# Rebuilding the prologue and the first unit of a decoder layer: first rotation on VectorE, loads and weights in parts, slot inner products straight from PSUM

### Which function is being tuned?

```python
q = rope(heads(x @ Wq.T));  k = rope(heads(x @ Wk.T));  v = heads(x @ Wv.T);  g = x @ Wg.T
s = heads(clip(x @ Ws1.T @ Ws2.T + bs2, -32, 32))      # 64 slots a head; the inner width of Ws1 is 16
es = exp(s);  enz = 1 / cumsum(es, axis=time)
A  = where(causal, q @ k.T * DK**-0.5, 0)
qv = softmax(enz * (A @ es), axis=-1)
o  = where(causal, (qv * enz) @ es.T, 0) @ v
out = (rmsnorm(o) * g_norm * silu(g)) @ Wo.T
```

### Which lines change?

Six things are done, all in the prologue and the first unit but the last.

- Loads: cos and sin come ahead of the weights of v and g, those come in two halves, and x of batch 1 comes ahead of x of batches 2 and 3.
- The first rotation of q leaves ScalarE and GpSimd: VectorE multiplies the swapped halves by sin out of PSUM and subtracts.
- The weights of v and g of the first pair are split by halves, each with its own semaphore.
- The inner slot products of batches 0 and 1 are not copied to SBUF in full: ScalarE writes the rounded high part from PSUM, and VectorE subtracts it from PSUM.
- The inner products of batch 1 and of batches 2 and 3 move from behind the first scores into the first step, which has a body of its own on each engine; the low part for batches 2 and 3 is made on GpSimd at the end of its first step.
- The low part of a later pair's slot weights is made on VectorE at the end of the step with b = 2, no more at the start of the step with b = 3.

`S1_CHUNKS` gives the PSUM bank and the columns of each chunk of s1.

```diff
...
+        s1_raw = mneg[:, 0, :]
...
-        S1_CHUNKS = ((6, slice(0, T)), (6, slice(T, 2 * T)), (7, slice(2 * T, 4 * T)))
+        S1_CHUNKS = ((6, slice(0, T)), (7, slice(T, 2 * T)), (6, slice(2 * T, 4 * T)))
...
-                sp.dma_start(raw_tiles[:, :, W_VG], by_tile[:, :, W_VG]).then_inc(ld_wv0, 16)
-                sp.dma_start(wraw[:, W_S:W_END], w_pairs[0][:, W_S:W_END]).then_inc(ld_wv0, 16)
-                sp.dma_start(con[:, :], consts).then_inc(ld_con, 16)
-                sp.dma_start(xraw[:, :, T:B * T], x_feat[:, :, T:B * T]).then_inc(ld_xr, 16)
+                sp.dma_start(con[:, C_COS:C_TRI], consts[:, C_COS:C_TRI]).then_inc(ld_cos, 16)
+                for k in range(KT):
+                    sp.dma_start(raw_tiles[:, k, W_VG], by_tile[:, k, W_VG]).then_inc(ld_wv0[k], 16)
+                sp.dma_start(wraw[:, W_S:W_END], w_pairs[0][:, W_S:W_END]).then_inc(ld_ws0, 16)
+                sp.dma_start(con[:, C_TRI:C_END], consts[:, C_TRI:C_END]).then_inc(ld_con, 16)
+                sp.dma_start(xraw[:, :, T:2 * T], x_feat[:, :, T:2 * T]).then_inc(ld_x1, 16)
+                sp.dma_start(xraw[:, :, 2 * T:B * T], x_feat[:, :, 2 * T:B * T]).then_inc(ld_xr, 16)
...
+                    for k in range(KT):
+                        if n == 0 and k == 1:
+                            pe.wait_ge(wv1_ok, 1)
+                        mm = passes(ps_vg[:, tt, :], [(xh[:, k, t], xl[:, k, t], wh[:, k, W_VG], wl[:, k, W_VG])], k == 0, k == KT - 1)
+                    mm.then_inc(pe_vg, 1)
...
                 def slots(n):
-                    pe.wait_ge(ac_swq, n + 1)
+                    if n == 0:
+                        pe.wait_ge(ve_qsin, 2)
+                    else:
+                        pe.wait_ge(ac_swq, n)
...
                 def scores(u):
-                    pe.wait_ge(po_qr, u + 1)
+                    if u == 0:
+                        pe.wait_ge(ve_qr, 1)
+                    else:
+                        pe.wait_ge(po_qr, u)
...
-                pe.wait_ge(x_ok, 1)
+                pe.wait_ge(x0_ok, 1)
                 project_q(0)
                 project_k(0)
                 pe.wait_ge(ws1_ok, 1)
                 slot_inner(0)
-
-                pe.wait_ge(ld_con, 16)
                 for tt in range(TT):
                     project_vg(0, tt)
                 pe.wait_ge(s1_ok, 2)
                 slots(0)
                 scores(0)
-
-                pe.wait_ge(x_ok, 2)
-                pe.wait_ge(s1_full, 1)
-                slot_inner(1)
-                slot_inner(2)
...
+                def first_step():
+
+                    pe.wait_ge(x1_ok, 1)
+                    project_q(1)
+                    slot_scores(0)
+                    carried_state(0)
+                    project_k(1)
+                    slot_inner(1)
+                    turn_scores(0)
+                    project_vg(1, 0)
+                    pe.wait_ge(s1_ok, 4)
+                    slots(1)
+                    turn_probs(0)
+                    project_vg(1, 1)
+                    token_weights(0)
+                    pe.wait_ge(s1_hi, 2)
+                    carried_outputs(0)
+                    pe.wait_ge(xr_ok, 1)
+                    slot_inner(2)
+                    outputs(0)
...
-                def inner_full(c):
+                def inner_high(c):
 
                     bank, t = S1_CHUNKS[c]
                     act.wait_ge(s1_mm, c + 1)
-                    act.activation(s1_raw[:, t], ps[:, bank, 0:t.stop - t.start], ACT.Identity,
-                                   bias=con[:, C_ONECOL:C_ONECOL + 1]).then_inc(s1_full, 1)
+                    act.activation(s1[:, t], ps[:, bank, 0:t.stop - t.start], ACT.Identity,
+                                   bias=con[:, C_ONECOL:C_ONECOL + 1]).then_inc(s1_hi, 1)
 
                 act.wait_ge(ld_wq0, 16)
                 copy(wh[:, :, W_Q], raw_tiles[:, :, W_Q]).then_inc(wq_hi, 1)
                 split_k(0)
                 act.wait_ge(ld_ws1, 16)
                 copy(ws1h, ws1_raw).then_inc(ws1_hi, 1)
-                act.wait_ge(ld_wv0, 32)
-                split_vg(0)
+                act.wait_ge(ld_wv0[0], 16)
+                copy(wh[:, 0, W_VG], raw_tiles[:, 0, W_VG]).then_inc(wv_hi, 1)
+                act.wait_ge(ld_wv0[1], 16)
+                copy(wh[:, 1, W_VG], raw_tiles[:, 1, W_VG]).then_inc(wv1_hi, 1)
                 split_ws2(0)
-                swap_q(0)
+                act.wait_ge(ld_x1, 16)
+                copy(xh[:, :, T:2 * T], xraw[:, :, T:2 * T]).then_inc(x1_hi, 1)
+                act.wait_ge(ld_con, 16)
+                inner_high(0)
                 swap_k(0)
-                act.wait_ge(ld_con, 16)
-                inner_full(0)
-                act.wait_ge(s1_full, 1)
-                copy(s1[:, 0:T], s1_raw[:, 0:T]).then_inc(s1_cp, 1)
-                act.wait_ge(ld_xr, 16)
-                copy(xh[:, :, T:B * T], xraw[:, :, T:B * T]).then_inc(x_hi, 1)
                 gate_tanh(0, 0)
                 values(0, 0)
-                exp_slots(0)
                 gate_tanh(0, 1)
                 values(0, 1)
+                exp_slots(0)
...
+                def first_step():
+                    off_diagonal(0)
+                    act.wait_ge(ld_xr, 16)
+                    copy(xh[:, :, 2 * T:B * T], xraw[:, :, 2 * T:B * T]).then_inc(xr_hi, 1)
+                    swap_q(1)
+                    copy_state(0)
+                    inner_high(1)
+                    exp_scores(0)
+                    gate_tanh(1, 0)
+                    values(1, 0)
+                    swap_k(1)
+                    exp_slots(1)
+                    square_sums(0)
+                    act.wait_ge(s1_mm, 3)
+                    act.activation(s1_raw, ps[:, S1_CHUNKS[2][0], :], ACT.Identity, bias=con[:, C_ONECOL:C_ONECOL + 1]).then_inc(s1_full, 1)
+                    act.wait_ge(s1_full, 1)
+                    copy(s1[:, S1_CHUNKS[2][1]], s1_raw).then_inc(s1_hi, 1)
...
-                def low_inner(t, n, done):
-
-                    ve.wait_ge(s1_cp, n)
+                def low_inner(c):
+
+                    bank, t = S1_CHUNKS[c]
+                    ve.wait_ge(s1_hi, c + 1)
                     for q in (32, 96):
-                        ve.tensor_tensor(s1[q:q + 32, t], s1_raw[q:q + 32, t], s1[q:q + 32, t].bitcast(F32), ALU.subtract).then_inc(done, 1)
+                        ve.scalar_tensor_tensor(out=s1[q:q + 32, t], in0=ps[q:q + 32, bank, 0:t.stop - t.start], scalar=con[q:q + 32, C_ONECOL:C_ONECOL + 1],
+                                                in1=s1[q:q + 32, t].bitcast(F32), op0=ALU.add, op1=ALU.subtract).then_inc(s1_ok, 1)
...
+                def first_q_sin():
+
+                    ve.wait_ge(pe_q, 1)
+                    for a, o in ((64, 0), (0, 64)):
+                        ve.tensor_tensor(heads(qsin[o:o + 64, :]), heads(ps_q[a:a + 64, :]), sin[a:a + 64, :].unsqueeze(1).broadcast_to([64, 2, T]), ALU.mult).then_inc(ve_qsin, 1)
+
+                def first_q():
+                    ve.wait_ge(ve_qcos, 1)
+                    ve.wait_ge(ve_qsin, 2)
+                    ve.tensor_tensor(qr[:, :], qcos[:, :], qsin[:, :], ALU.subtract).then_inc(ve_qr, 1)
 
                 ve.wait_ge(ld_xf, 16)
                 ve.tensor_copy(xh[:, :, 0:T], xraw[:, :, 0:T]).then_inc(x0_hi, 1)
                 ve.wait_ge(x0_hi, 1)
-                low_x(slice(0, T))
+                low_x(slice(0, T), x0_ok)
                 ve.wait_ge(wq_hi, 1)
                 low_part(W_Q).then_inc(w_q, 1)
                 ve.wait_ge(wk_hi, 1)
                 low_part(W_K).then_inc(w_k, 1)
                 ve.wait_ge(ws1_hi, 1)
                 ve.tensor_tensor(ws1l, ws1_raw, ws1h.bitcast(F32), ALU.subtract).then_inc(ws1_ok, 1)
-                ve.wait_ge(ld_con, 16)
+                ve.wait_ge(ld_cos, 16)
                 times_cos(0, ps_q, qcos, pe_q, po_qr, ve_qcos)
+                first_q_sin()
                 times_cos(0, ps_k, kcos, pe_k, po_kr, ve_kcos)
                 low_ws2(0)
-                low_inner(slice(0, T), 1, s1_ok)
-                ve.wait_ge(x_hi, 1)
-                low_x(slice(T, B * T))
-                gates(0, 0)
+                first_q()
+                low_inner(0)
                 clip(0)
-                gates(0, 1)
+                ve.wait_ge(x1_hi, 1)
+                low_x(slice(T, 2 * T), x1_ok)
                 cumulate(0)
-                inverse_sums(0)
...
                 def step(u):
-                    if b == 3 and p + 1 < PAIRS:
-                        low_ws2(p + 1)
...
+                    if b == 2 and p + 1 < PAIRS:
+                        low_ws2(p + 1)
                     causal_weights(u)
...
+                def first_step():
+                    causal_scores(0)
+                    gates(0, 0)
+                    times_cos(1, ps_q, qcos, pe_q, po_qr, ve_qcos)
+                    inverse_sums(0)
+                    scaled_scores(0)
+                    gates(0, 1)
```

(128 more changed lines are left out.)

21 lines of the change are left out of this document (5 added, 16 removed).

### What does the profiler show before the change?

One profiled execution on the slowest core, in us unless ns is written; L12 is line 12 of the kernel. 1 busy time (PEld: TensorE's weight loads), 2 busy tenths in 40 slices (PEclk: granted clock), 3 DMA queues, 4 the chain that ended last, 5 costly groups with the idle time before them and its releaser, 6 DMA issues.

```text
span 522.2 us, 11372 instructions
## 1 busy us (share of the span) xinstructions
PE 502.8 (96%) x3730; PEld 439.2 (84%) x3730; DVE 419.5 (80%) x876; ACT 328.4 (63%) x973; POOL 280.0 (54%) x280
## 2 busy tenths in 40 slices
PE   5789999999999999999999999999999998999996
PEld 5678888888888888888888888888888866889895
DVE  3678888888888888888888888888888889677675
ACT  4566766676767676767676767676767664636633
POOL 2455755685568555845585558555855574112011
PEclk9799999999999999999999999999999999999999
DMA  8175020002000200020001001100000020000001
GB/s 284 73 271 240 2 85 3 21 1 87 2 21 3 86 1 22 2 87 2 20 13 77 1 22 33 54 8 16 1 2 3 0 82 2 1 1 21 22 0 41
DMA packets 5737, 22.36 MB, mean 43 GB/s; under 512 B 560, under 2 KB 1840, under 8 KB 4144
## 3 DMA queue, kind: packets, MB, share of 16 engines
q1 hardware_dynamic: 5680, 21.64, 11.5%
HBM read 20.59 MB, written 1.05 MB: 41 GB/s over the span
## 4 chain that ended last, share of the span: by engine, by line
PE 87%; DVE 2%; issue 1%; POOL 1%; ACT 1%; POOLq 0%; ACTq 0%; DVEq 0%
PE ps L285 51%; PE ps L340 5%; PE ps L351 3%; PE ps L418 3%; PE ps L410 3%; PE ps L409 3%; PE ps L341 2%; PE ps L385 2%; PE ps L480 2%; PE ps L503 2%; PE ps L400 1%; PE ps L375 1%; PE ps L330 1%; PE ps L386 1%; PE ps L369 1%
## 5 line engine op out<-in xcount | busy, mean ns | idle before, releaser
L627 ACT ACTIVATE rot<-ps 64x256 f32<-64x256 f32 (+1 forms) x192 | 86.3, 449 | 51.0 <-DVE rot L899 48.4
L285 PE MATMUL ps<-xh,wh 128*128 128x256 f32 x256 | 79.2, 309 | 6.2 <-DVE wl L987 6.2
L285 PE MATMUL ps<-xh,wl 128*128 128x256 f32 x256 | 73.5, 287 | 0.0
L285 PE MATMUL ps<-xl,wh 128*128 128x256 f32 x256 | 73.4, 287 | 0.0
L1295 POOL TENSOR_TENSOR rot<-rot,con 128x256 f32<-128x256 f32 x64 | 47.1, 735 | 46.0 <-ACT rot L627 46.0
L1304 POOL TENSOR_TENSOR rstd<-ss,con 128x4 f32<-128x4 f32 x32 | 33.0, 1032 | 68.4 <-DVE ss L961 68.4
L285 PEld LDWEIGHTS ps<-xh,wh 128*128 128x128 f32 x256 | 50.1, 196 | 11.6 <-DVE xl L1012 6.2
L930 DVE RECIPROCAL enzT<-cum 128x256 f32<-128x256 f32 x32 | 56.1, 1753 | 1.1
L285 PE MATMUL ps<-wh,xh 128*128 128x512 f32 x128 | 55.6, 434 | 0.0
L1281 POOL TENSOR_TENSOR rot<-rot,con 128x512 f32<-128x512 f32 x32 | 41.1, 1286 | 24.7 <-ACT rot L627 23.2
L1299 POOL TENSOR_TENSOR rot<-rot 128x256 f32<-128x256 f32 x64 | 48.2, 754 | 8.5
(11 more groups left out here) (146 smaller groups left out, 1499.4 us busy)
## 6 DMA issues: line engine op xcount, KB each, us to landing
wraw<-w_pairs SPq DMA_DIRECT2D x7, 1088.0 KB, 4.9
woraw<-wo_pairs SPq DMA_DIRECT2D x8, 256.0 KB, 2.6
ctxf<-ctx_feat SPq DMA_DIRECT2D x1, 2048.0 KB, 7.9
ctxt<-ctx_tok SPq DMA_DIRECT2D x1, 2048.0 KB, 12.4
acc<-x_tok SPq DMA_DIRECT2D x1, 1024.0 KB, 9.1
w1raw<-w SPq DMA_DIRECT2D x1, 1024.0 KB, 14.4
rot<-w SPq DMA_DIRECT2D x1, 1024.0 KB, 4.8
ctxf<-x_feat SPq DMA_DIRECT2D x1, 768.0 KB, 7.4
```

What stands on the lines that cost most here:

```text
L285: mm = pe.matmul(o, a, b, start=first and n == 0, stop=last and n == len(ops) - 1)
L627: return act.activation(o, i, ACT.Copy)
```

### How long did it take before?

| | |
|---|---|
| time, median of 3 (lowest, highest) | 524.0 us (523.29, 524.2) |
| profiled execution, its own time | 524.03 us |
| span of its profile | 522.2 us |
| mean granted TensorE clock | 0.992 |
| busy over the span: PE, DVE, ACT, POOL | 502.8 us (96%), 419.5 us (80%), 328.4 us (63%), 280.0 us (54%) |
| chain of waits that ended last, share on PE | 87% |

### What happened to the run time?

Faster: a run takes 1.4% less time than it did.

| | before | after |
|---|---|---|
| time, median | 523.77 us (523.29 to 524.2, 4 runs) | 516.01 us (515.37 to 516.39, 4 runs) |
| ratio, 95% interval | | 0.9856 [0.9841, 0.9871] |
| span of the profile | 522.2 us | 514.4 us |
| mean granted clock | 0.992 | 0.998 |
| PE, DVE, ACT, POOL busy | 502.8, 419.5, 328.4, 280.0 us | 497.8, 414.9, 327.1, 279.4 us |

The kernel is faster by 1.44%, 7.8 us.

The account below looks back on a forecast made before the run. TensorE was taken as the bound from the second unit on. The terms, 7 - 1 to 2 - 1, gave a gain of about 4.5 us and a forecast of 519.4 us, range 516.5 to 522.6.

Parts of the forecast that it names:

- TensorE saturates from unit 2 on, and what is won in front reaches the end whole: From the second unit on TensorE is the bound, so time won before it saturates reaches the end whole.
- Unit 1's projection starts about 7 us sooner, near 18 us: Prologue: unit 1's projection starts near 18 us instead of 24.84, a gain of about 7 us.
- Because q's rotation leaves GpSimd's queue: Prologue, reason for the 7 us: two operations of about 1.29 us each leave GpSimd's queue ahead of k's rotation.
- The moved inner products give back 1 to 2 us: Inner products of the other batches, moved behind unit 1's projection: about 2 us at full clock, partly in gaps; 1 to 2 lost.
- GpSimd's low part for batches 2 and 3 takes about 4.8 us and holds step 1 up by 1 us: Ahead of unit 0's normalisation: twice 2.39 us, about 4.8 us, may hold TensorE up by about 1 us in step 1.
- The sooner slot weights are worth next to nothing: Low part of later pairs' slot weights made sooner: worth next to nothing, since TensorE is busy for all 14.00 us.
- The other way: VectorE's queue and GpSimd's block stall TensorE in steps 0 and 1, clock falls; about 526 us; slower given 0.07.
- the sum's second half: The amounts given back: 1 to 2 us for the moved inner products and 1 us for GpSimd's low part.
- The first half: The sum's gain: about 7 us from unit 1's projection starting sooner, in the prologue.

### Why was the prediction wrong?

**What makes the gain.** About 5 of the 7.8 us are the prologue: with its five parts (rotation, unit 0's inner products from PSUM, place of the others, x in pieces, loads and weights in halves) undone together and the rest of the change kept, the kernel took 521.3 us instead of 516.0. They shorten one chain of waits. TensorE stood 1.43 us for unit 0's inner products, then 1.52 us for GpSimd's last step of k's rotation, which took 2.05 us beside a subtraction of VectorE; in that second wait the clock fell to 0.50, and the other inner products, which came next, took 3.98 us at that clock. After, the first wait is gone and the second is 1.10 us, the clock stays at 1.00, and those products lie in the first step, where they take 0.69 and 1.50 us. Of the rest, about 1.2 us are the low part of later slot weights made at the end of the step with b = 2, and about 1 us the order within the first step.

**No part carries it alone.** Four of the five parts were undone singly: rotation 516.7 us and x in one piece 516.7, neither clear of noise; the other inner products' place 517.3; unit 0's inner products through SBUF 518.1, of which most was a fall of the clock in the profiled execution. The loads and halves were not undone alone; added to the other four they took 519.3 us to 521.3. There the profile shows GpSimd's step beside the subtraction again (2.06 us for 0.73), but the intervals of the two ratios overlap. Parts hide behind each other, and whether the clock falls changes the sum.

**Point by point.**

- *TensorE saturates from unit 2 on, and what is won in front reaches the end whole.* Right: the lead is 6.54 us at unit 3, and nothing of it is lost behind.
- *Unit 1's projection starts about 7 us sooner, near 18 us.* Right in the number: 18.20 us, 6.6 sooner. Of that, 3.98 us are the inner products that no longer stand ahead of it, 1.8 us the sooner slot scores, and the rest mainly the shorter second wait and the scores at the higher clock.
- *Because q's rotation leaves GpSimd's queue.* Wrong: with the rotation put back on ScalarE and GpSimd the kernel took 516.7 us, and the time from TensorE's first inner product to unit 2's projection grew by 0.18 us only. In the kernel after, GpSimd stands idle from 11.41 to 13.76 us, when it waits for the swap of k; the two operations fit there. So the 7 us came out by luck.
- *The moved inner products give back 1 to 2 us.* Right for the products, wrong for the step. With them put back between the scores and unit 1's projection, the time from that projection to unit 2's fell from 13.41 us to 12.11, so they cost 1.3 us. But before it was 13.22: the rest of the first step became 1.1 us shorter, for which the sum had no term. Before, that step began at clock 0.50 and TensorE waited 0.54 us for ScalarE's swap of q; the new order puts a projection there. With the five prologue parts undone and this order kept it took 12.36 us.
- *GpSimd's low part for batches 2 and 3 takes about 4.8 us and holds step 1 up by 1 us.* Wrong: it took 2.64 us, and step 1 is no longer than before (12.80 us from unit 1's carried state to unit 2's, 12.92 before). I had doubled a row of 2.39 us, measured while VectorE subtracted in the same tile; it ended 0.61 us behind VectorE's end.
- *The sooner slot weights are worth next to nothing.* Wrong: with that part alone undone the kernel took 517.4 us, 1.4 more, and the traces give about 0.2 us at six of seven changes of pair. Before, VectorE's low part stood there beside GpSimd's split of the weights of v and g and took 0.77 to 0.90 us; at the one change where it took 0.41 nothing was lost. After, it takes 0.29.
- *The other way: new stalls and a fall of the clock in steps 0 and 1, about 526 us.* It did not come: TensorE's clock stayed at 1.00 there.

So the step that failed is the sum's second half: 2 to 3 us were given back where the first step grew by 0.2 us, since its new order gained 1.1 and GpSimd's 1 us did not come; and the slot weights, put at nothing, gave 1.2 us. With these set right, 6.6 - 0.2 + 1.2 gives 7.6 us, for 7.8 measured. The first half had the right number for a wrong reason.

**Why I did not see the slot weights.** I read TensorE as busy for 14.00 of 14 us, but that stretch (138 to 152 us) holds no change of pair. One that does shows little more, from 169.26 to 182.31 us:
```profile
169.26:182.31 13.05, 13.01 (x104) 11.27 (x101) 11.23 (x23) 7.89 (x26) 7.19 (x9) 1.00 0.25 88
```
The first numbers are the length and TensorE's busy time: 13.01 of 13.05 us. Matmuls overlap in the profile and their ends are modelled, so most of a gap of 0.3 us between two starts does not show there. The distance between the same instruction of successive units shows it: 13.05 us at this change of pair, 12.80 mostly elsewhere.

**What stays open.** The order within the first step was not undone by itself; its 1 us is read from traces. Nor were the low parts of the moved inner products run alone, and no run left the slot weights late with GpSimd's split moved away from them. What share the clock has is not fixed: in one series executions of the kernel before at a mean granted clock of 0.999 or 1.000 took 521.9 to 522.4 us, those at 0.997 or below 523.2 to 524.3, so a lower clock costs that kernel 1 to 2 us, and about 6 of the 7.8 us are there without it. With the five prologue parts undone it was the same: 519.2 and 519.4 us at 0.999, 520.8 to 522.3 below.

### What carries over to other kernels?

Where one engine is the bound, compare the starts of the same instruction from one iteration to the next: a step that is 0.2 us longer at nearly every fourth iteration shows there, and busy shares hide it. Before pricing work that moves into a stage, look for the idle time and the clock of that stage, since it may cost nothing there; and do not scale a duration that was measured beside another engine's work by its size. When several parts shorten one chain of waits, undoing them singly tells little, and undoing them one on top of the other, with a trace each time, shows which collision returns.

### What did the runs show of the hardware?

- GpSimd's operation on 128 x 256 took 0.73 us by itself. In six kernels it began while VectorE subtracted two SBUF tensors, and ended 0.58 or 0.59 us behind VectorE's end each time: before (VectorE to 18.92 us, GpSimd to 19.50), after (16.88 and 17.46), with x in one piece (17.09 and 17.67), with five parts undone (18.80 and 19.38), with the slot weights late (16.63 and 17.21), with the rotation put back (18.02 and 18.61). So it was held up until the other had ended, and not slowed in part. The Trainium skill, "SBUF — State Buffer", section "SBUF: two separate sides", says this: the port pair that the two share is an exclusive lock, and the one that comes second "fully blocks". These traces agree.
- The other way round too: VectorE's subtraction of the low slot weights (64 x 128) took 0.29 us after, all eight times. Before, it began all eight times while GpSimd was at an operation on two SBUF tensors, took 0.41 to 1.12 us, and ended 0.14 to 0.16 us behind that operation's end.
- The clock does not follow from the length of one wait: TensorE stood idle 1.74 us in the profiled execution with unit 0's products through SBUF, and the clock fell to 0.50 behind it; with rotation, those products and the others' place undone it stood idle 1.9 us, and the next six microseconds were at 1.00.
